# A decoder layer on one core: the order of work of every engine queue chosen again

**Profiler page.** One profiled execution on the slowest core, in us unless ns is written; L12 is line 12 of the kernel. 1 busy time (PEld: TensorE's weight loads), 2 busy tenths in 40 slices (PEclk: granted clock), 3 DMA queues, 4 the chain that ended last, 5 costly groups with the idle time before them and its releaser, 6 DMA issues.

```text
span 145.8 us, 4773 instructions
## 1 busy us (share of the span) xinstructions
PE 131.6 (90%) x1737; PEld 92.3 (63%) x1737; DVE 129.0 (88%) x424; ACT 113.4 (78%) x313; POOL 99.0 (68%) x211
## 2 busy tenths in 40 slices
PE   6999999999997999999999999987999979998450
PEld 1965456566583575776585885865878867776220
DVE  0136999999997999999999899999999999999972
ACT  3225466649978698888999998799899999999850
POOL 0001228535967547787979789889889999999761
PEclk9999999999999999999999999999999999999997
DMA  4999671762758451071164289757984320511222
GB/s 140 274 302 261 249 211 40 191 213 42 243 49 197 125 143 21 22 179 39 25 153 119 53 201 220 174 147 236 236 123 112 40 54 18 148 40 36 78 75 72
DMA packets 24712, 19.33 MB, mean 133 GB/s; under 512 B 13168, under 2 KB 20208, under 8 KB 24688
## 3 DMA queue, kind: packets, MB, share of 16 engines
q1 hardware_dynamic: 24400, 18.76, 49.5%
q10 hardware_dynamic: 288, 0.26, 0.5%
HBM read 14.16 MB, written 2.10 MB: 112 GB/s over the span
## 4 chain that ended last, share of the span: by engine, by line
PE 52%; DVE 24%; ACT 8%; DMA 5%; SPq 4%; issue 4%; POOL 1%; POOLq 0%
PE banks L809 17%; DVE x L2107 9%; PE banks L829 7%; PE banks L856 7%; ACT probs L1478 4%; PE banks L815 4%; PE banks L863 4%; DMA xT_s<-xT 3%; PE banks L846 3%; PE banks L839 3%; DMA x1T_b<-x_b 2%; PE banks L821 2%; PE banks L870 2%; DVE att L2117 2%; DVE x L2093 2%
## 5 line engine op out<-in xcount | busy, mean ns | idle before, releaser
L388 POOL TENSOR_SCALAR_AFFINE_SELECT probs<-probs 128x512 f32<-128x512 f32 x64 | 40.8, 657 | 6.2 <-ACT probs L1478 5.9
L2107 DVE TENSOR_REDUCE x<-banks 128x4 f32<-128x512 f32 x64 | 41.5, 680 | 1.1 <-PE banks L839 1.1
L1478 ACT ACTIVATE probs<-banks 128x512 f32<-128x512 f32 x64 | 33.8, 602 | 1.5 <-PE banks L856 1.3
L377 POOL TENSOR_TENSOR rstd<-ve,power 128x1 f32<-128x1 f32 x48 | 27.8, 590 | 10.1 <-DVE ve L2079 9.9
L809 PE MATMUL banks<-w_in,xT_s 128*128 128x512 f32 x60 | 28.6, 601 | 0.4 <-DMA xT_s<-xT 0.4
L1496 ACT ACTIVATE dev<-r,total 128x256 f32<-128x256 f32 x48 | 24.4, 513 | 2.1 <-DVE r L2067 0.7
L856 PE MATMUL banks<-x1T,keys 32*128 32x128 f32 x512 | 18.8, 283 | 1.9 <-DVE x L2107 0.8
L856 PEld LDWEIGHTS banks<-x1T,keys 32*128 32x128 f32 x512 | 15.8, 186 | 6.1 <-DVE x L2107 2.1
L863 PE MATMUL banks<-probs,vals 128*32 128x128 f32 x512 | 17.5, 276 | 0.0
L829 PE MATMUL banks<-w_out,yT_s 128*128 128x256 f32 x64 | 17.0, 388 | 0.0
L809 PEld LDWEIGHTS banks<-w_in,xT_s 128*128 128x128 f32 x60 | 10.7, 190 | 9.8 <-issue 7.7
(11 more groups left out here) (79 smaller groups left out, 242.8 us busy)
## 6 DMA issues: line engine op xcount, KB each, us to landing
vals<-ctxV SPq DMA_DIRECT2D x16, 256.0 KB, 3.9
keys<-ctxK SPq DMA_DIRECT2D x16, 256.0 KB, 3.3
xT_s<-xT SPq DMA_DIRECT2D x16, 128.0 KB, 3.2
x_s<-x SPq DMA_DIRECT2D x16, 128.0 KB, 3.3
out<-res SPq DMA_DIRECT2D x16, 128.0 KB, 1.8
fw_s<-ffn_wT SPq DMA_DIRECT2D x1, 256.0 KB, 4.3
fv_s<-ffn_vT SPq DMA_DIRECT2D x1, 256.0 KB, 4.6
woT_s<-w_oT SPq DMA_DIRECT2D x1, 256.0 KB, 4.6
```

The lines of the kernel that those rows point to most:

```text
L377: nc.gpsimd.tensor_tensor(rstd[i][n % RING][:], ve[i][n % RING][:], power[:], ALU.pow).then_inc(rstd_done[i], 1)
L388: nc.gpsimd.affine_select(out=part, in_=part, compare_op=ALU.is_ge, fill=0.0, base=0, pattern=[[0, GH], [1, TOK]], channel_multiplier=-1). ...
L1478: nc.scalar.activation(probs[n % RING][:, c, :, :].rearrange("p g q -> p (g q)"), p[SCORES[n][c]][:], ACT.Exp, scale=HD ** -0.5).then_inc( ...
L2107: nc.vector.tensor_reduce(x1[n % X1R][:, c::GH, HD], p[APPROX[n][c]][:].rearrange("p (h k) -> p h k", h=GH), AX.X, ALU.max, negate=True).t ...
```

**Starting point.**

| | before |
|---|---|
| median of 3 runs | 146.95 us (146.61 to 147.73) |
| the profiled execution, own time | 147.53 us |
| its span in the trace | 145.8 us |
| TensorE matmul busy | 131.6 us (90%) |
| VectorE busy | 129.0 us (88%) |
| ScalarE busy | 113.4 us (78%) |
| GpSimd busy | 99.0 us (68%) |
| chain that ended last, by engine | TensorE 52%, VectorE 24%, ScalarE 8%, DMA 5% |

**Reference program.**

```python
q, kv = x @ W_q.T, x @ W_kv.T                          # split into 16 heads of 16
qf, kvf = l2_normalise(fft(q)), l2_normalise(fft(kv))   # along the 16 features of a head
kvf = cumsum(kvf, axis=tokens)
x = layernorm(x + ifft(qf * kvf).real @ W_o.T)
s = causal(x_heads @ ctx_heads.T / 4)                   # cross attention, keys = values = ctx
x = layernorm(x + softmax(s) @ ctx_heads)
x_q = where(x > 0.33, 0.5, where(x < -0.33, -0.5, 0))
x = layernorm(x + x_q @ (ternary(weight) + rram_variation).T)
```

**Patch.** The functions of the steps stay as they are. The order of the steps in all five queues, the places of the semaphore waits, and the bank tables are replaced by new ones. The steps that go to another queue are:

| step | batches | from | to |
|---|---|---|---|
| `normalise_x1` | 0 | VectorE | ScalarE |
| `result` | 0 | VectorE | ScalarE |
| `round_x1` | 8, 12 | ScalarE | VectorE |
| `ternary_above` | 4, 8 | GpSimd | VectorE |
| transpose of `xq` | 10 | TensorE, ScalarE copy | DMA |

A ScalarE `normalise_x1` or `result` also takes a `shift_of` on VectorE, so two of those are new. The diff, cut to the bank tables, the first loads, the start of VectorE and the moved transpose:

```diff
-PROJ = (1, 2, 0, 3, 4, 0, 5, 6, 3, 6, 4, 5, 0, 3, 5, 6)
+PROJ = (1, 2, 0, 1, 4, 2, 5, 1, 5, 1, 2, 7, 4, 5, 3, 5)
...
-XQT = (0, 0, 0, 0, 0, 0, 0, 0, 0, 0, 2, 5, 6, 5, 6, 5)
+XQT = (0, 0, 0, 0, 0, 0, 0, 0, 0, 0, 0, 2, 1, 2, 1, 2)
...
             sp.dma_start(first_s[:], kv_dft).then_inc(in_first, 16)
             load_xT(0)
             sp.dma_start(wq_s[1][:], w_q[1]).then_inc(in_q[1], 16)
+            load_x(0)
+            load_xT(1)
+            load_x(2)
+            sp.dma_start(fw_s[:], ffn_wT).then_inc(in_fw, 16)
+            load_xT(2)
+            sp.dma_start(pairs_s[:], pairs).then_inc(in_pairs, 16)
             sp.dma_start(idftT_s[:], idftT).then_inc(in_idft, 16)
-            load_x(2)
-            load_xT(1)
-            sp.dma_start(fw_s[:], ffn_wT).then_inc(in_fw, 16)
-            sp.dma_start(fv_s[:], ffn_vT).then_inc(in_fv, 16)
             sp.dma_start(upto_s[:], upto).then_inc(in_upto, 16)
             sp.dma_start(woT_s[:], w_oT).then_inc(in_wo, 16)
+            load_keys(0)
+            load_xT(5)
+            load_xT(4)
+            load_x(1)
+            load_x(3)
             load_xT(3)
-            load_xT(4)
-            load_x(3)
-            load_xT(2)
-            sp.dma_start(ident_s[:], ident).then_inc(in_ident, 16)
-            sp.dma_start(pairs_s[:], pairs).then_inc(in_pairs, 16)
+            sp.dma_start(fv_s[:], ffn_vT).then_inc(in_fv, 16)
+            load_keys(1)
+            load_x(4)
             sp.wait_ge(proj, 1)
             load_xT(6)
...
+            sp.wait_ge(xq_done, 11)
+            transpose_xq(10)
...
-            dve.wait_ge(squared, 1)
-            sum_squares(0)
             nc.vector.memset(power[:], -0.5).then_inc(power_set, 1)
             dve.wait_ge(in_fw, 16)
             ffn_high()
+            dve.wait_ge(squared, 1)
+            sum_squares(0)
+            dve.wait_ge(ffn_seq, 1)
+            ffn_sign()
             dve.wait_ge(rsA_squared, 1)
             half_step(0)
...
-            dve.wait_ge(squared, 2)
             sum_squares(1)
             dve.wait_ge(squared, 3)
             sum_squares(2)
-            ffn_sign()
+            dve.wait_ge(in_fv, 16)
+            ffn_sum()
+            dve.wait_ge(cum, 1)
+            straight_products(0)
+            cross_products(0)
...
```

More of the change, by code:

```diff
@@ L207, in _ @@
             load_xT(9)
+            sp.wait_ge(x1_b_done_dve, 1)
+            transpose_x1_b(0)
+            load_xT(8)
+            load_vals(1)
+            load_vals(0)
+            sp.wait_ge(added[0], 2)
+            load_x(7)
+            load_keys(3)
+            load_vals(5)
+            sp.wait_ge(x1_b_done, 1)
+            transpose_x1_b(1)
             load_keys(4)
             load_keys(2)
-            load_xT(8)
+            load_vals(2)
+            load_x(6)
+            load_vals(4)
@@ L211, in _ @@
             load_xT(10)
[L212 to L225, removed]
+            load_xT(13)
             load_xT(11)
-            sp.wait_ge(added[0], 5)
@@ L243, in _ @@
-            load_xT(13)
-            load_xT(12)
+            sp.wait_ge(added[0], 7)
+            load_x(12)
+            sp.wait_ge(x1_b_done, 4)
+            sp.wait_ge(approx, 3)
+            transpose_x1_b(4)
+            load_vals(3)
+            load_xT(12)
+            load_keys(6)
+            sp.wait_ge(xq_done, 1)
+            transpose_xq(0)
+            load_keys(5)
+            sp.wait_ge(scored, 3)
+            load_keys(8)
+            load_x(8)
+            load_x(11)
             sp.wait_ge(x1_b_done, 5)
@@ L298, in _ @@
[L298 to L305, removed]
+            load_keys(11)
+            store(2)
+            sp.wait_ge(x1_b_done, 10)
+            transpose_x1_b(11)
+            load_vals(13)
+            load_keys(13)
+            load_vals(9)
+            load_vals(12)
+            sp.wait_ge(out_ready_dve, 1)
@@ L401, in _ @@
             y_imaginary(0)
+            clear_x1(3)
+            pool.wait_ge(in_ident, 16)
+            const_ident()
+            pool.wait_ge(in_pairs, 16)
+            const_pairs(0)
             pool.wait_ge(straight, 2)
@@ L467, in _ @@
             negative_mean(5, 0)
-            y_real(8)
+            y_real(7)
+            pool.wait_ge(y_cos, 8)
+            y_imaginary(7)
+            pool.wait_ge(exps[0], 2)
+            mask(1, 0)
+            pool.wait_ge(added[1], 1)
+            negative_mean(0, 1)
+            y_real(8)
+            pool.wait_ge(exps[1], 2)
+            mask(1, 1)
+            pool.wait_ge(added[0], 7)
+            negative_mean(6, 0)
+            pool.wait_ge(exps[3], 2)
+            mask(1, 3)
             pool.wait_ge(exps[2], 2)
             mask(1, 2)
[L471 to L479, removed]
             pool.wait_ge(ve_done[1], 1)
             root(0, 1)
+            pool.wait_ge(ve_done[0], 7)
+            root(5, 0)
+            root(6, 0)
             pool.wait_ge(y_cos, 9)
             y_imaginary(8)
-            pool.wait_ge(ve_done[0], 7)
-            root(6, 0)
             pool.wait_ge(x2_done, 1)
             ternary_above(0)
-            negative_mean(6, 0)
-            pool.wait_ge(exps[3], 3)
-            mask(2, 3)
+            clear_x1(5)
             pool.wait_ge(exps[1], 3)
             mask(2, 1)
+            mask(2, 3)
+            pool.wait_ge(exps[2], 3)
+            mask(2, 2)
             pool.wait_ge(added[1], 2)
             negative_mean(1, 1)
-            pool.wait_ge(exps[0], 3)
             mask(2, 0)
-            mask(2, 2)
             pool.wait_ge(ve_done[1], 2)
             root(1, 1)
-            pool.wait_ge(added[0], 8)
-            negative_mean(7, 0)
             pool.wait_ge(x2_done, 2)
             ternary_above(1)
+            pool.wait_ge(exps[1], 4)
+            mask(3, 1)
             pool.wait_ge(exps[2], 4)
@@ L507, in _ @@
             mask(3, 0)
-            pool.wait_ge(exps[1], 4)
-            mask(3, 1)
-            y_real(9)
+            pool.wait_ge(added[0], 9)
+            negative_mean(8, 0)
             pool.wait_ge(exps[3], 4)
             mask(3, 3)
-            pool.wait_ge(added[2], 1)
-            negative_mean(0, 2)
+            y_real(9)
             pool.wait_ge(y_cos, 10)
             y_imaginary(9)
-            pool.wait_ge(straight, 11)
+            root(7, 0)
+            pool.wait_ge(added[1], 3)
+            negative_mean(2, 1)
+            negative_mean(0, 2)
             y_real(10)
@@ L520, in _ @@
             root(0, 2)
-            pool.wait_ge(added[1], 3)
-            negative_mean(2, 1)
+            negative_mean(7, 0)
             pool.wait_ge(y_cos, 11)
@@ L561, in _ @@
             mask(5, 2)
-            pool.wait_ge(added[0], 11)
+            mask(5, 0)
+            negative_mean(2, 2)
+            y_real(12)
+            pool.wait_ge(ve_done[2], 3)
+            root(2, 2)
             negative_mean(10, 0)
@@ L734, in _ @@
             root(11, 2)
-            negative_mean(14, 1)
             pool.wait_ge(ve_done[1], 15)
             root(14, 1)
-            pool.wait_ge(added[1], 16)
-            negative_mean(15, 1)
+            negative_mean(14, 1)
             pool.wait_ge(added[2], 13)
@@ L964, in _ @@
             attend(3)
+            cumulate(6)
+            pe.wait_ge(added[0], 4)
             pe.wait_ge(x1T_copied, 1)
-            pe.wait_ge(crossed, 6)
             score(0)
-            pe.wait_ge(added[0], 4)
-            cumulate(6)
             pe.wait_ge(normed, 8)
@@ L972, in _ @@
             project(9)
-            pe.wait_ge(added[0], 5)
-            pe.wait_ge(exps[3], 1)
+            pe.wait_ge(exps[1], 1)
+            pe.wait_ge(crossed, 7)
             pe.wait_ge(x1T_b_in[1], 16)
@@ L977, in _ @@
             approximate(1)
-            pe.wait_ge(exps[1], 1)
-            pe.wait_ge(y_done, 6)
+            pe.wait_ge(normed, 9)
             transpose_y(5)
-            pe.wait_ge(normed, 9)
+            pe.wait_ge(added[0], 5)
             cumulate(8)
+            pe.wait_ge(exps[2], 1)
             cumulate(7)
-            pe.wait_ge(maxed[0], 2)
+            pe.wait_ge(yT_copied, 6)
             pe.wait_ge(masked[0], 1)
@@ L1063, in _ @@
             weigh(2, 1)
-            pe.wait_ge(added[0], 8)
+            pe.wait_ge(maxed[2], 5)
             pe.wait_ge(yT_copied, 9)
@@ L1075, in _ @@
             pe.wait_ge(normed, 12)
-            cumulate(10)
-            pe.wait_ge(added[0], 9)
             cumulate(11)
-            pe.wait_ge(added[2], 1)
+            pe.wait_ge(att_done, 3)
             pe.wait_ge(exps[3], 4)
@@ L1083, in _ @@
             approximate(5)
-            pe.wait_ge(att_done, 3)
+            pe.wait_ge(added[2], 1)
             pe.wait_ge(masked[0], 4)
@@ L1115, in _ @@
             approximate(6)
-            pe.wait_ge(normed, 13)
-            attend(9)
-            pe.wait_ge(exps[2], 5)
+            transpose_x1(5)
+            pe.wait_ge(exps[3], 5)
             pe.wait_ge(xT_in[2], 48)
             project(14)
-            pe.wait_ge(added[0], 10)
```

(226 more changed lines are left out.)

1163 lines of the change are left out of this document (523 added, 640 removed).

**Predicted.** TensorE and VectorE were taken to bound the kernel together, so reordering wins only VectorE's idle time. 1.5 us won against 1.1 us added made 0.4 us less, 146.6 us, with a range of 144.7 to 148.8 us.

**After the run.** Run time went down by 0.96%.

| | before | after |
|---|---|---|
| median of 20 runs each | 147.3 us | 145.97 us |
| ratio after / before | | 0.9904, 95% interval 0.9882 to 0.9927 |
| the profiled execution, own time / span | 147.53 / 145.8 us | 146.02 / 144.2 us |
| TensorE matmul busy | 131.6 us | 132.1 us |
| VectorE busy | 129.0 us | 129.4 us |

The kernel became faster by 0.96%, 1.4 us. One run of the kernel after, at 148.83 us, was in a slower state of the chip and is left out of the ratio. The time is inside the range and on the side that was forecast, but the forecast gain was 0.4 us. VectorE's busy time rose by 0.34 us (129.35 against 129.01), and its idle time fell from 16.8 to 14.9 us; the two together make up the 1.6 us between the two spans.

The account below looks back on a forecast made before the run.

Parts of the forecast that it names:

- the net is 1.1 us more on the engine that ends the chain: VectorE: 1.94 us of roundings, comparisons and shifts added, 0.85 us of one normalisation and one result lost.
- two roundings at 476 ns: VectorE: two added roundings priced at 476 ns, part of the 1.94 us of added work.
- TensorE's wait of 0.4 us: Opening: the third input load, sixteenth in the first queues, goes out earlier, taking away TensorE's 0.4 us wait.
- Two steps of the feed-forward weights move up into VectorE's idle time: Opening, VectorE: two steps move into the start's idle time, put at 0.8 us of 1.86 us.
- Two engines bound this kernel together: From 11 to 29 us TensorE is busy 17.64 of 18 us, VectorE 16.14; reordering can only win VectorE's idle.
- The tail's 0.3 us: Last 11 us, the last batch's dependent chain: 0.3 us won of VectorE's 4.27 us idle.
- The way to the other side: Second feed-forward table behind ten more loads and late transposes put 2 us idle into VectorE; about 148.6 us.

**Why the prediction was wrong about the size of the gain.**

The main cause of the gain is shown for the changed kernel: the input load of batch 2, xT(2), goes out eighth instead of fourteenth in SyncE's queue (sixteenth with the two of ScalarE's queue, as the prediction counted), and TensorE's third projection no longer waits for it. With that one load put late again the changed kernel took 147.0 us, 0.9988 of the kernel before (0.9959 to 1.0016), where the change as it stands is at 0.9904 (0.9882 to 0.9927).

The prediction won 1.2 us in the opening (0.4 us by the load, 0.8 us by two steps of the feed-forward weights moved up) and lost 0.8 us by all the rest (1.1 us of work added on VectorE, less 0.3 us won in the tail), which left 0.4 us. With only the old opening put back, that is the old order of the first loads and the old places of three early steps, the changed kernel took 146.87 us, 1.0000 of the kernel before (0.9971 to 1.0029). So the opening is worth 1.4 us, near the forecast 1.2 us, but by luck, as its two terms were off in opposite directions; and the rest cost nothing, uncertain by 0.4 us, where 0.8 us had been charged.

- The step that failed, and made 0.4 us out of 1.4, is "the net is 1.1 us more on the engine that ends the chain". VectorE's busy time grew by 0.34 us. The five groups whose steps moved grew by about 0.6 us together, and the others shrank a little. The largest piece, two roundings at 476 ns, was priced from a single instruction; the three of the kernel after take 305 ns on the mean. And the time did not grow by even that. In three traces with the new tail VectorE's idle there shrank by about 0.5 us (below), which would offset it; no run took the added work out alone, so this offset is argued and not shown.
- The other term that was mis-sized is "TensorE's wait of 0.4 us" for the third load. It was read from one execution of the kernel before. TensorE starts at a slower pace and left it at different times in the profiled executions. In that one it took about 330 ns for each weight load of its folds on `wq_s`, so it came to the third projection at 11 us, just ahead of the load. In the execution of another kernel with the same first loads the same weight loads took 191 ns, TensorE came 1.1 us earlier and waited 1.42 us for the load; the projection again started near 11.4 us. The load, not TensorE, set the time of that projection in both. The runs put the term at 1.2 us (0.84% of 147 us; the two intervals together leave it uncertain by about 0.5 us).
- "Two steps of the feed-forward weights move up into VectorE's idle time", put at 0.8 us: too much. With the two steps, and the copy of the folded output weights, put back in their old places, the changed kernel was still at 0.9924 (0.9897 to 0.9951). They are worth 0.2 points, 0.3 us, and not clear of zero. In the trace of before the longest of VectorE's waits from 11 to 29 us, 0.82 us ahead of its third sum of squares at 14.06 us, was itself for the projection that waited for the load, by way of ScalarE's squares.
- Behind these two lies one slip: the wait was taken as a fixed size. It is the difference of two arrivals, the load's and TensorE's, and how far TensorE's can move from run to run was not asked.
- "Two engines bound this kernel together" held: a delay of the opening was still there at the end. Of two kernels that differ by the opening alone, both profiled with TensorE early at its faster pace, one was 1.20 us behind at the first batch's scores and 1.07 us at the last one's. In another pair, the changed kernel with the old opening against the change as it stands, 1.45 us became 0.86 us, and nearly all of that difference is one wait of VectorE, 0.58 us at 110 us, that only the latter trace shows.
- The tail's 0.3 us did not come in the profiled execution after the change: VectorE idled 4.25 us in its last 11 us, against 4.07 us before. The granted clock fell to 0.55 in 138 to 140 us, the level of 1.2 GHz for most of it, with TensorE idle for 0.47 to 0.75 us between its last pieces of work; the last feed-forward took 1.46 us, the one before it 0.83. In the trace of before such waits stood there too, but the clock held at 1.00 until 144 us and the last feed-forward took 0.83 us. In the three profiled executions that share the new tail and have another opening the last feed-forward took 0.83 us, and VectorE idled 3.55 to 3.61 us. So the term was about right where the clock held. Here are the last 11 us of the kernel before and of the changed one with the load late (columns as in the earlier trace rows):

```profile
134.80:145.80 11.00, 3.72 (x30) 2.20 (x27) 6.93 (x31) 4.91 (x15) 5.67 (x14) 0.93 0.22 75
```

```profile
133.90:144.90 11.00, 4.04 (x33) 2.49 (x30) 7.43 (x33) 5.23 (x17) 6.26 (x14) 0.94 0.22 75
```

- The way to the other side, late transfers, was real and small. In the profiled execution after the change VectorE waited 0.34 us for the second feed-forward table (which stands behind eleven more loads than before, not ten) and 0.58 us, at 110 us, for a feed-forward whose transposed input had landed late. That way had been put at 2 us.

The rest of the new order, for all its size, earned nothing by itself that can be measured. But the opening did not earn its 1.4 us alone either. Much the same opening in the kernel before gave only 0.9982 (0.9953 to 1.0010). The opening alone, 0.18 points, and the rest alone, nothing, make 0.78 points less than the 0.96 of both, which is more than the intervals together (about 0.5). Why was not found. Part of it can be chance: where TensorE left its slower pace late, the new opening brought the first scores forward by 0.33 us in one pair of traces, and by 1.20 us in a pair where it left early. Another may be a wait of 1.00 us for one late transpose at 45 us in the trace of before. With that transpose alone moved into its turn the kernel before ran at 0.9998 (0.9968 to 1.0029); with that and the new opening together at 0.9942 (0.9914 to 0.9969). Whether it is worth something only once the opening is clear, or only in some executions, these intervals do not tell.

**What to carry to other kernels.**

A wait for a load is as long as the load is late against its consumer, so look at when both arrive before pricing it: where the consumer's pace varies from run to run, the wait of one trace may be its smallest. In a kernel whose engines are full from the first batch to the last, little of what is lost in the opening is made good later: of 1.20 us at the first batch 1.07 us were left at the last. There the position of one small load among the first ones can decide whether a thousand lines of new order earn anything. Before crediting a whole rearrangement, undo its parts one by one, and also try them alone: here one line put back took nearly all of the gain with it, and much the same opening without the rest earned hardly any.

Work that moves to a busy engine is not yet time. Price it by the mean of many instructions, and ask whether the same change also shortens that engine's waits: here 1.1 us was charged, 0.34 us stood in the trace, and none of it in the time.

**What the runs showed of the hardware.**

TensorE leaves its slower pace at very different times in executions that have the same instructions up to there: in the trace of before the weight loads on `wq_s` took 329 ns and the first ones on `xT_s` still 238 ns on the mean, in the trace after 191 and 190 ns, and the first projections started 0.85 us apart (7.26 and 6.41 us). The Trainium skill, "TensorE: Matmul & The Clock Gate", Part 1, says that the number of matmuls that run at the lower clock differs between runs of one kernel; if the slower weight loads are the lower clock, these traces agree, with this spread. The granted clock of the windows does not show it: it reads 1.00 in this stretch of both.

The issue of one transfer on SyncE's queue took 0.9 to 1.5 us longer in one trace than in another, and not on the same transfer: the load of x(6) took 2.10 us in the trace of before and 0.58 us in that of the kernel before with the new opening, where the transpose behind it took 2.11 us instead of 1.19.
